# A 128x1024 memset on GpSimd among the indirect transfers of a graph kernel

## The diff under test

A tile `spacer` of 128x1024 float32 is added, which nothing reads. GpSimd sets it to zero behind every second round of four writes from round 35 on, behind every ninth gather of a step (counted anew in each step), and behind each turn of eight gathers of the attention. Each memset but the first waits until the one before it has ended. Nothing else is changed.

```diff
--- before.py
+++ after.py
@@ -43,6 +43,8 @@
 CHUNKS = 7
 LOAD_ROUNDS = 5
 ADD_CHUNKS = 1
+SPACER = 1024
+SPACED_GATHERS = 9
 HB = 4
 FAR = 33
 LN_BLOCKS = 14
@@ -1121,6 +1123,7 @@
     e_bias = sb("e_bias", [1, 8 * D])
     bad = sb("bad", [P, 5])
     deg = sb("deg", [P, 2, NB])
+    spacer = sb("spacer", [P, SPACER])
     root = sb("root", [P, 2, NB])
     fix = sb("fix", [P, 2, NB])
     arena = sb("arena", [P, ARENA])
@@ -1273,6 +1276,7 @@
     att_tables = sem("att_tables")
     att_cleared = sem("att_cleared")
     steps_done = sem("steps_done")
+    spaced = sem("spaced")
     ones_row = sem("ones_row_x1")
     y_made = sem("y_made")
     y_stored = sem("y_stored")
@@ -1445,6 +1449,15 @@
 
     def run_pool(pool):
         gp = nc.gpsimd
+        spacers = [0]
+
+        def space():
+
+            if spacers[0]:
+                pool.wait_ge(spaced, spacers[0])
+            pool.memset(spacer[:, :], 0.0).then_inc(spaced, 1)
+            spacers[0] += 1
+
         for r in range(ROUNDS):
             c = r // CHUNK
             if r % CHUNK == 0:
@@ -1464,6 +1477,8 @@
                 else:
                     gp.indirect_dma_start(out=dense, out_offset=bass.IndirectOffsetOnAxis(ap=dense_idx[:, t:t + 1].bitcast(U32), axis=0),
                                          in_=add_w[:, t:t + 1], in_offset=None).then_inc(added[s], 16)
+            if r % 2 and r >= ADD_CHUNKS * CHUNK:
+                space()
 
         for s in range(STREAMS):
             pool.wait_ge(added[s], 16 * ROUNDS)
@@ -1477,6 +1492,8 @@
                     t = DENSE_TILES + i * TPI + s
                     gp.indirect_dma_start(out=rows_in[:, n % ROWS, s, :], out_offset=None, in_=node_rows[k % 2],
                                          in_offset=bass.IndirectOffsetOnAxis(ap=src_idx[:, t:t + 1].bitcast(U32), axis=0)).then_inc(gathered[n % ROWS], 16)
+                    if (i * TPI + s + 1) % SPACED_GATHERS == 0:
+                        space()
 
         pool.wait_ge(steps_done, 1)
         base_v = base_p.rearrange("p (r u) -> p r u", u=2)
```

## What the kernel has to compute

```python
# L0: deg from edge weights and self loops, wn = w * inv_sqrt_out[s] * inv_sqrt_in[d]
def step(h, _):
    agg = jax.ops.segment_sum(h[s] * wn[:, None], d, num_segments=n)
    return ((1.0 - ALPHA) * agg + ALPHA * feat_0, None)
...
x = _layernorm(x + _L0_gnn_ref(x, edge_weight, src, dst), axis=-1)
# L1: Qh, Kh, Vh from x, Eh from edge_attr
score = Kh[src] * Qh[dst] * inv_sqrt_d * Eh
score = jnp.exp(jnp.clip(score.sum(-1, keepdims=True), -5.0, 5.0))
wV = jax.ops.segment_sum(Vh[src] * score, dst, num_segments=n)
...
x = _layernorm(x + _L1_gnn_ref(x, edge_attr_64, edge_index, ...), axis=-1)
```

## Where the time went without the edit

| | |
|---|---|
| profiled execution | 11631.53 us, span 11629.5 us |
| POOL (GpSimd) busy | 8397.7 us (72%), 8640 instructions |
| PE (TensorE) busy | 9117.8 us (78%) |
| DVE (VectorE) busy | 5470.6 us (47%) |
| chain that ended last | POOL 64%, issue 20%, PE 11%, DVE 2%, DMA 2% |
| its longest lines | POOL L1478 48%, POOL L1493 13%, PE L1989 7% |
| about 1817 to 9372 us | the ten steps |
| about 9505 to 11629 us | the attention |

### One profiled run, no edit

The page is one execution under the profiler, slowest core; times in us unless marked ns, Lnnn a source line. Parts: engine busy times, 40 slices in busy tenths (PEclk is TensorE's granted clock), DMA queues, the critical chain, the costliest instruction groups (busy, mean ns, idle before and its releaser), DMA issues.

```text
span 11629.5 us, 138426 instructions
## 1 busy us (share of the span) xinstructions
PE 9117.8 (78%) x48612; PEld 5533.1 (48%) x48612; DVE 5470.6 (47%) x16349; ACT 693.5 (6%) x2111; POOL 8397.7 (72%) x8640
## 2 busy tenths in 40 slices
PE   6999905777777777777777777777777778998888
PEld 6999902333333333333333333333333356776666
DVE  8888802433434434344343343443434445555555
ACT  2333300000000000000000000000000010000000
POOL 3657777777777777777777777777777747777777
PEclk5555558989989999899898998999989956555666
DMA  9994317999999999999999999999999944454444
GB/s 397 394 406 156 118 23 287 389 334 384 379 330 385 361 349 385 326 384 370 337 385 329 383 377 332 386 362 347 384 325 381 366 134 136 136 139 135 135 134 116
DMA packets 1628611, 3464.33 MB, mean 298 GB/s; under 512 B 726352, under 2 KB 742131, under 8 KB 1627910
## 3 DMA queue, kind: packets, MB, share of 16 engines
q1 hardware_dynamic: 1155718, 2953.47, 68.7%
q0 software_dynamic: 285376, 296.48, 9.5%
q10 hardware_dynamic: 186816, 205.43, 5.2%
HBM read 3157.69 MB, written 296.72 MB: 297 GB/s over the span
## 4 chain that ended last, share of the span: by engine, by line
POOL 64%; issue 20%; PE 11%; DVE 2%; DMA 2%; ACT 0%; SPq 0%; DVEq 0%; POOLq 0%; ACTq 0%
POOL arena L1478 48%; POOL arena L1493 13%; PE banks L1989 7%; PE banks L1990 3%; POOL dense L1465 2%; DVE arena L1708 1%; PE banks L2068 1%; DMA arena<-node_rows,src_idx 1%; DMA dense<-arena 0%; PE banks L2090 0%; DVE arena L1725 0%; ACT arena L1530 0%; DVE arena L1724 0%; DMA x_sb<-in_edge_weight_dram 0%; PE banks L2040 0%
## 5 line engine op out<-in xcount | busy, mean ns | idle before, releaser
L1478 POOL DMA_INDIRECT arena<-node_rows,src_idx x5880 | 5619.3, 956 | 1930.6 <-issue 1788.3
L2021 PE MATMUL banks<-arena,u_sb 128*64 128x512 f32 (+1 forms) x9800 | 2399.3, 626 | 363.8 <-DMA arena<-dense 363.5
L2021 PE MATMUL banks<-arena 128*64 128x512 f32 (+1 forms) x9800 | 2406.7, 629 | 0.0
L2040 PE MATMUL banks<-arena 128*64 128x128 f32 x11760 | 954.9, 299 | 1718.2 <-DMA arena<-node_rows,src_idx 1714.3
L1796 DVE TENSOR_TENSOR arena<-banks,arena 128x104 f32<-128x104 f32 (+20 forms) x1030 | 260.6, 258 | 4192.7 <-PE banks L2040 4158.2
L1493 POOL DMA_INDIRECT arena<-kv_rows,src_idx x1568 | 1620.9, 1034 | 589.0 <-issue 477.1
L1781 DVE TENSOR_SCALAR arena<-banks,rel,w_tab 128x128 f32<-128x128 f32 x5880 | 1963.8, 403 | 166.1 <-DVE arena L1811 51.7
L2040 PEld LDWEIGHTS banks<-arena 128*64 128x64 f32 x11760 | 718.0, 147 | 2093.8 <-issue 2074.6
L2021 PEld LDWEIGHTS banks<-arena,u_sb 128*64 128x64 f32 x9800 | 888.2, 148 | 1512.1 <-issue 1423.0
L2021 PEld LDWEIGHTS banks<-arena 128*64 128x64 f32 x9800 | 894.7, 149 | 1149.4 <-issue 1113.8
L1989 PE MATMUL banks<-arena 128*128 128x98 f32 x3136 | 1140.3, 467 | 79.6 <-ACT arena L1530 79.4
(11 more groups left out here) (177 smaller groups left out, 5692.1 us busy)
## 6 DMA issues: line engine op xcount, KB each, us to landing
arena<-dense SPq DMA_DIRECT2D x3920, 512.0 KB
arena<-dense SPq DMA_DIRECT2D x980, 448.0 KB
dense<-blank SPq DMA_DIRECT2D x4, 50176.0 KB, 401.2
arena<-in_dst_dram SPq DMA_DIRECT2D x195, 512.0 KB
arena<-node_rows,src_idx POOLq DMA_INDIRECT x5880
arena<-in_edge_attr_dram SPq DMA_DIRECT2D x195, 256.0 KB
dense<-blank SPq DMA_DIRECT2D x1, 43904.0 KB, 381.5
arena<-key_rows ACTq DMA_DIRECT2D x21, 1792.0 KB, 14.2
```

The costliest lines, as they stand in the source:

```text
L1478: gp.indirect_dma_start(out=rows_in[:, n % ROWS, s, :], out_offset=None, in_=node_rows[k % 2], in_offset=bass.IndirectOffsetOnAxis(ap=src_ ...
L2021: last = mm(banks[h * D:(h + 1) * D, nth % 2, 0:c], u_of[k % 2][:, j * D:(j + 1) * D], ring[:, u % SLOTS, h * 512:h * 512 + c], start=m % ...
L2040: last = mm(win[h * D:(h + 1) * D, o:o + P], rows_in[:, n % ROWS, s, :], hot[:, n % 2, s, :], start=s < 2, stop=s >= TPI - 2, tile_positio ...
```

## Expected

The prediction took GpSimd's queue to bound the steps and the attention. It added 846 memsets at 1.05 us, 890 us, and nothing for the setup, to the kernel's time, and forecast 12560 us, range 12250 to 12800.

## On the chip

The edit cost 7.3% of the run time.

The kernel went from 11644.99 us to 12499.47 us (medians of eight runs each): the ratio is 1.073, 95% interval 1.0718 to 1.0741, or 854 us more. The profiled executions differ by 866.4 us of span (11629.5 and 12495.9).

What follows compares the result with a forecast made beforehand.

Steps and rivals of the forecast that it cites:

- The direction, and the cause: Steps and attention: GpSimd's own queue sets the time, so each memset in it lengthens them; chance of slower 0.75.
- The price of one memset: Steps and attention: 1024 columns estimated at 1.05 us, from memsets of 64 and 128 columns at 148 and 208 ns.
- this filling: Steps and attention: a memset fills the 0.30 us issue gap already there, making about 630 us instead of 890.
- The attention: Attention stage: GpSimd's 1568 gathers make its whole 2.1 ms, and 196 added memsets cost 1.05 us each.
- The setup: Setup: 105 memsets counted at nothing, as each fits into the writes' wait of about 2.8 us after each four.
- The sum: Whole kernel: 846 memsets of steps and attention at 1.05 us make 890 us, with nothing for the setup.
- The other side: Steps and attention: memsets drain back pressure, gathers speed up by at least their cost; about 11500 us; chance of faster 0.19.

## Afterwards

### Why the prediction was right, and which of its terms were not

**The direction, and the cause.** The prediction held that GpSimd's own queue of indirect transfers sets the end of the steps and of the attention, so that a memset put into it is paid in full. That is what happened, and it is the main cause of the 854 us: each of the 650 memsets of the steps put 0.83 us between two gathers that had followed each other at 1.26 us, and the steps grew by 535.5 us. With the same 951 memsets writing 128 columns instead of 1024 the kernel took 11720.2 us, 69 us more than the kernel before measured beside it, instead of 854: what costs is GpSimd's time on the columns, not the interruption.

**The price of one memset.** It was estimated at 1.05 us from memsets of 64 and 128 columns. One of 1024 columns took 971 ns, and it filled about 0.14 us of the issue gap, the 0.30 us of idle between two gathers (0.17 us were left), so its price was 0.82 to 0.83 us. The prediction named this filling as a possibility and did not take it as the likeliest case; by its figure the steps would have grown by 683 us instead of 535.5.

**The attention.** It was counted like the steps, 196 times 1.05 is 206 us. It grew by 280: 161 us are the memsets' time, and 119 us are gathers that got longer. The step that failed is that a memset only takes its own time. In each turn of eight gathers two of VectorE's operations read both operands from SBUF: the picks, a comparison over 128x1024, and the messages, a product over 128x512. A gather that starts while one of them runs is held to about its end: up to 2.0 us instead of 0.96. After the change VectorE waits in nearly all turns (187 of 196) for gathers to land, and these operations stand at nearly fixed places, the messages about 5.6 and the picks about 8.6 us after the turn's last gather began; the memset behind the last gather moved the starts of the next turn's gathers so that one is held by each operation in nearly all turns (195 by the picks and 174 by the messages, against 176 and 41 before, and by more each: the picks took 183 us in place of 108). With the memset behind the fourth gather of a turn instead of the eighth, nothing else changed, the kernel took 12368.2 us, 131 less, and the gathers lost 136 us of duration. The Trainium skill, "SBUF — State Buffer", section "SBUF: two separate sides", states that VectorE and GpSimd share a port pair under an exclusive lock, which a VectorE operation with two SBUF inputs holds against a GpSimd operation that reads SBUF, and that the loser blocks fully. The trace agrees for these gathers: they were held by up to 1.0 us, and one that began in an operation with an operand in PSUM took its 0.96 us. It shows the blocking in this order only: before the change 125 of the picks began while a gather ran, and they took 1.22 to 1.24 us, no longer than the others.

**The setup.** It was counted at zero, since indirect writes of GpSimd's were seen to wait 2.8 us for earlier ones at about 815 us. It grew by 52.3 us for 105 memsets. The reading was right at that place and was carried too far: up to the 336th of the 980 writes the memsets cost nothing (that write even starts 2 us earlier), and from there on they are paid more and more. Behind about 1500 us writes ran back to back at 1.27 us before the change, with hardly a wait left to fill, and there two rounds (eight writes and a memset) grew from 10.2 to 11.0 us.

**The sum.** Steps and setup and attention together were forecast at 890 us and came to 868 by the trace: 148 too many in the steps, and 74 and 52 too few in the other two. The total was close by luck, because these errors cancel. Added to the 11659.6 us known before, 890 us make 12550; the forecast of 12560 us lies 10 above its own sum, and 12499.5 were measured.

**The other side.** The prediction's strongest rival was that the idle between gathers, and part of their 956 ns, is back pressure which a memset would let drain, so that the kernel gets faster. That is refuted: the gathers behind a memset start 0.17 us after it instead of 0.30, which is all that came back, and the steps' gathers take the same 956 ns.

### What to carry to other kernels

Where an engine does nothing but issue transfers and its issue rate sets the end, price every instruction put into its queue at its duration less the part of the issue gap that it fills, and look at each stretch of a stage for waits before counting it as free there. Where VectorE and GpSimd work in a fixed rhythm, look also at which of VectorE's operations read two operands from SBUF and at what time a GpSimd instruction starts against them: moving the memset within the turn was worth 131 us here, against about 161 us that the memsets took themselves.

### What the runs showed of the hardware

- An indirect gather was held only if it started while a VectorE operation with both operands in SBUF ran. Before the change one started 0.35 us ahead of the picks, overlapped them and took 0.96 us; the next started within them and took 1.14. After the change 50 gathers started ahead of picks or messages and ran into them, and none was held; nor was any of the 186 that started within the second product of the scores, whose other operand lies in PSUM.
- It goes the other way too: with the memset behind the fourth gather, a 128x64 clip on VectorE, with its operand and its result in SBUF, took up to 1.77 us instead of 0.195, and 63 of the 64 that took over 0.3 us ended 0.05 us behind a memset's end. Of these 63, 57 had begun before the memset, up to 0.74 us, while the gather ahead of it ran. Gathers alone held clips too: 24 before the change, by up to 0.25 us, each to the end of a gather. Why a clip that begins so far ahead waits for the memset is not shown. The same section of the Trainium skill's "SBUF — State Buffer" states that VectorE's two-port modes contend for this pair as well; no row shows which mode the clip ran in.
- A memset of GpSimd on 128 partitions of float32 took 223 ns for 128 columns and 971 ns for 1024, so 0.83 ns for a further column (748 ns over 896).
- An indirect gather of 128 rows has a steady price on GpSimd where nothing holds it: a median of 0.956 us and 0.30 us of idle, alike for rows of 256 bytes in the steps and of 512 bytes in the attention, whether it came behind a gather or a memset, apart from the 0.14 us that a memset fills.
